# A gated long-convolution block with a ternary FFN: work moved from VectorE to ScalarE and GpSimd, loads in more pieces, new orders

## What was changed

- ScalarE adds the skip tap to the taps and issues their write to device memory; the first context piece is now issued by SyncE, not ScalarE. The loads are cut into 15 pieces instead of 12 and reordered, the gate weight ahead of the wait for the written taps.
- The first norm of tiles 0 to 3 moves from GpSimd to ScalarE (as scale and shift, the shift formed on VectorE); tiles 4 to 7 stay.
- The negated mean of the second norm is gone (ScalarE forms mean minus x, and the inverse scale has the sign). The gate scale goes to ScalarE and the output scale to GpSimd; the up scale is divided out of the hidden quantisation, so `us` and `hrec` go and a `floor` column, formed on ScalarE, replaces the constant.
- The hidden rounding of tile 3 goes to GpSimd. Tile 7's is halved: maximum in two parts and a join, the first half rounded and copied by ScalarE, the second rounded by GpSimd, transposed into the gate's bank and copied by VectorE.
- `add_skip` reads the anti-identity from PSUM, where TensorE transposes it. The warming matmuls go from 22 to 15.
- The call lists of all five engines are in a new order.

```diff
-    POOL_ROUNDS = (4, 5, 6, 7)
-    TOEP_GROUPS = ((0, 2), (2, 4), (4, 8), (8, 16))
-    K_GROUPS = ((0, 1), (1, 3), (3, 8))
-    X_GROUPS = ((0, 2), (2, 8))
+    POOL_ROUNDS = (3, 4, 5, 6)
+    POOL_NORMS = (4, 5, 6, 7)
+    TOEP_GROUPS = ((0, 2), (2, 4), (4, 6), (6, 10), (10, 16))
+    K_GROUPS = ((0, 1), (1, 3), (3, 5), (5, 8))
+    X_GROUPS = ((0, 2), (2, 4), (4, 8))
...
             load_x(0)
+            load_k(0)
+            load_first_toep()
             load_k(1)
             load_x(1)
-            sp.wait_ge(s_tapsd, 1)
-            sp.dma_start(taps_dram, taps_sb[:, 0:P + L]).then_inc(s_tapsw, 16)
             load_weight(0, w_gate)
             sp.wait_ge(s_tapsw, 16)
+            load_toep(2)
             load_toep(1)
+            load_x(2)
             load_k(2)
             load_weight(1, w_up)
-            load_toep(2)
+            load_toep(3)
+            load_toep(4)
             load_weight(2, w_down)
-            load_toep(3)
+            load_k(3)
...
+            def round_second_half(t):
+                pool.wait_ge(s_hinv, t + 1)
+                h = hid[:, t % HID_RING, HF:F]
+                nc.gpsimd.tensor_scalar(h, h, hinv[:, t:t + 1], MAGIC, ALU.mult, ALU.add).then_inc(s_hrl, 1)
+            def out_scale(t):
+                pool.wait_ge(s_hs, t + 1)
+                pool.wait_ge(s_dsc, 1)
+                nc.gpsimd.tensor_scalar(os_[:, t:t + 1], hs[:, t:t + 1], xs[:, t:t + 1], dscale[:], ALU.mult,
+                                        ALU.mult).then_inc(s_os, 1)
...
+            def apply_first(t):
+                act.wait_ge(s_nb1, t + 1)
+                if t >= 2:
+                    act.wait_ge(s_qp, t - 1)
+                nc.scalar.activation(xn[:, t % 2], x_sb[:, t], ACT.Identity, bias=shift1[:, t:t + 1],
+                                     scale=rstd1[:, t:t + 1]).then_inc(s_xn, 1)
             def centre(t):
-                act.wait_ge(s_nm, t + 1)
+                act.wait_ge(s_mv2, t + 1)
...
-                                     bias=negmean[:, t:t + 1]).then_inc(s_center, 1)
+                                     bias=mv2[:, t, 0:1], scale=-1.0).then_inc(s_center, 1)
+            def gate_scale(t):
+                act.wait_ge(s_xs, t + 1)
+                act.wait_ge(s_w127, 1)
+                nc.scalar.activation(gs[:, t:t + 1], wsc127[:, 0:1], ACT.Copy, scale=xs[:, t:t + 1]).then_inc(s_gs, 1)
+            def hidden_floor(t):
+                act.wait_ge(s_xrec, t + 1)
+                act.wait_ge(s_wfl, 1)
+                nc.scalar.activation(floor[:, t:t + 1], wfloor[:], ACT.Copy, scale=xrec[:, t:t + 1]).then_inc(s_floor, 1)
...
+            def add_taps():
+                act.wait_ge(s_taps, 16)
+                nc.scalar.activation(taps_sb[:, L - 1:L], taps_sb[:, L - 1:L], ACT.Identity,
+                                     bias=taps_sb[:, P + L:P + L + 1]).then_inc(s_tapsd, 1)
+                act.wait_ge(s_tapsd, 1)
+                act.dma_start(taps_dram, taps_sb[:, 0:P + L]).then_inc(s_tapsw, 16)
...
+            def shift_first(t):
+                dve.wait_ge(s_rs1, t + 1)
+                nc.vector.tensor_scalar(shift1[:, t:t + 1], mv1[:, t, 0:1], rstd1[:, t:t + 1], -1.0, ALU.mult,
+                                        ALU.mult).then_inc(s_nb1, 1)
-                nc.vector.tensor_scalar(negmean[:, t:t + 1], mv2[:, t, 0:1], -1.0, None, ALU.mult).then_inc(s_nm, 1)
-            def gate_up_scales(t):
-                dve.wait_ge(s_xs, t + 1)
-                dve.wait_ge(s_w127, 2)
-                nc.vector.tensor_scalar(gs[:, t:t + 1], xs[:, t:t + 1], wsc127[:, 0:1], None, ALU.mult).then_inc(s_gs, 1)
-                nc.vector.tensor_scalar(us[:, t:t + 1], xs[:, t:t + 1], wsc127[:, 1:2], None, ALU.mult).then_inc(s_gs, 1)
+            def hidden_max_part(t, f):
+                dve.wait_ge(s_hid, NF * t + f + 1)
+                nc.vector.tensor_reduce(hmp[:, f:f + 1], hid[:, t % HID_RING, f * FW:(f + 1) * FW], AX_X, ALU.max,
+                                        apply_absolute_value=True).then_inc(s_hmp, 1)
+            def hidden_max_join(t):
+                dve.wait_ge(s_hmp, NF)
+                nc.vector.tensor_scalar(hm[:, t:t + 1], hmp[:, 0:1], hmp[:, 1:2], None, ALU.max).then_inc(s_hm, 1)
             def hidden_scale(t):
                 dve.wait_ge(s_hm, t + 1)
-                dve.wait_ge(s_gs, 2 * (t + 1))
-                nc.vector.tensor_scalar(hs[:, t:t + 1], hm[:, t:t + 1], us[:, t:t + 1], Q_EPS, ALU.mult,
-                                        ALU.max).then_inc(s_hs, 1)
+                dve.wait_ge(s_floor, t + 1)
+                nc.vector.tensor_scalar(hs[:, t:t + 1], hm[:, t:t + 1], floor[:, t:t + 1], 1.0 / 127, ALU.max,
+                                        ALU.mult).then_inc(s_hs, 1)
             def hidden_invert(t):
                 dve.wait_ge(s_hs, t + 1)
-                nc.vector.reciprocal(hrec[:, t:t + 1], hs[:, t:t + 1]).then_inc(s_hrec, 1)
-            def hidden_inverse(t):
-                dve.wait_ge(s_hrec, t + 1)
-                nc.vector.tensor_scalar(hinv[:, t:t + 1], hrec[:, t:t + 1], us[:, t:t + 1], 127.0, ALU.mult,
-                                        ALU.mult).then_inc(s_hinv, 1)
-            def out_scale(t):
-                dve.wait_ge(s_dsc, 1)
-                nc.vector.tensor_scalar(os_[:, t:t + 1], hs[:, t:t + 1], dscale[:], None, ALU.mult).then_inc(s_os, 1)
+                nc.vector.reciprocal(hinv[:, t:t + 1], hs[:, t:t + 1]).then_inc(s_hinv, 1)
+            def copy_second_half(t):
+                dve.wait_ge(s_hpb, 1)
+                dve.wait_ge(s_y, t - 1)
+                nc.vector.tensor_scalar(hqT[:, t % 2, FT // 2:FT].rearrange("p f t -> p (f t)"), gateh[:, 0:HF], -HALF,
+                                        None, ALU.add).then_inc(s_hTb, 1)
...
-                dve.wait_ge(s_ident, 1)
-                nc.vector.scalar_tensor_tensor(out=toep[:, h, P:L], in0=anti[:], scalar=cst[:, h:h + 1],
+                dve.wait_ge(s_anti, 1)
+                nc.vector.scalar_tensor_tensor(out=toep[:, h, P:L], in0=tr[:, 0:P], scalar=cst[:, h:h + 1],
```

More of the change, by code:

```diff
@@ L135, in gated_block @@
         trh = tr[:].bitcast(F16)
+        gateh = gate[:].bitcast(F16)
         mixed = acc[:, 0:L]
@@ L338, in _ @@
             wrap(1)
+            rstd_first(4, 4)
+            rstd_second(0)
             apply_first(4)
@@ L344, in _ @@
             rstd_second(1)
-            apply_first(5)
             halve(3, 0)
             halve(3, 1)
+            apply_first(5)
             wrap(3)
             pairs(5)
+            apply_first(6)
             rstd_second(2)
-            apply_first(6)
+            pairs(6)
+            rstd_second(3)
+            apply_first(7)
             halve(4, 0)
-            rstd_second(3)
             halve(4, 1)
             wrap(4)
-            pairs(6)
-            apply_first(7)
+            pairs(7)
             halve(5, 0)
+            out_scale(0)
             halve(5, 1)
             wrap(5)
+            halve(6, 0)
             rstd_second(4)
-            pairs(7)
-            halve(6, 0)
             halve(6, 1)
@@ L367, in _ @@
             rstd_second(5)
+            out_scale(1)
+            out_scale(2)
             halve(7, 1)
+            rstd_second(6)
             wrap(7)
-            rstd_second(6)
+            round_hidden(3)
+            out_scale(3)
             rstd_second(7)
             round_hidden(4)
+            out_scale(4)
+            out_scale(5)
             round_hidden(5)
             round_hidden(6)
-            round_hidden(7)
+            out_scale(6)
+            round_second_half(7)
+            out_scale(7)
         @block.scalar
@@ L442, in copy_hidden, with round_first_half, copy_first_half @@
                                      bias=-HALF).then_inc(s_hT, 1)
+            def round_first_half(t):
+                act.wait_ge(s_hinv, t + 1)
+                h = hid[:, t % HID_RING, 0:HF]
+                nc.scalar.activation(h, h, ACT.Identity, bias=magicc[:], scale=hinv[:, t:t + 1]).then_inc(s_hr, 1)
+            def copy_first_half(t):
+                act.wait_ge(s_hp, t + 1)
+                act.wait_ge(s_y, t - 1)
+                nc.scalar.activation(hqT[:, t % 2, 0:FT // 2].rearrange("p f t -> p (f t)"), trh[:, 0:HF], ACT.Copy,
+                                     bias=-HALF).then_inc(s_hT, 1)
+            def add_taps():
[4 more added lines that the diff above has]
+                act.dma_start(taps_dram, taps_sb[:, 0:P + L]).then_inc(s_tapsw, 16)
             act.wait_ge(s_set, 3)
@@ L447, in _ @@
             nc.scalar.activation(tg[:], cst[:, H:H + 2], ACT.Tanh).then_inc(s_tg, 1)
+            add_taps()
+            apply_first(0)
             copy_q(0)
+            apply_first(1)
             sum_abs(0)
             copy_q(1)
-            sum_abs(1)
-            centre(0)
+            apply_first(2)
+            apply_first(3)
             round_weight(0)
             copy_q(2)
+            sum_abs(1)
+            copy_q(3)
```

(353 more changed lines are left out.)

144 lines of the change are left out of this document (64 added, 80 removed).

## The computation

```python
kv  = einsum('bhil,bhjl->bijhl', k, v)             # 8x8 pairs of channels in a head
y   = irfft(rfft(kv, 2L) * rfft(ssm_kernel, 2L))[..., :L]   # causal convolution along l
out = y + kv * D                                   # skip tap
out = einsum('bijhl,bhil->bjhl', out, q)           # q = layernorm(x)
x   = x + tanh(g_xattn) * out
h   = layernorm(x)
h   = sigmoid(bitlinear(h, w_gate)) * bitlinear(h, w_up)     # d_ff = 1024
x   = x + tanh(g_ffn) * bitlinear(h, w_down)
# bitlinear: activation rounded to 255 steps of its row's maximum,
# weight rounded to -1, 0, 1 times its mean magnitude
```

## Where the time went without the edit

| | |
|---|---|
| time, median of 3 (lowest to highest) | 97.94 us (97.28 to 99.69) |
| profiled execution: its time, span | 97.14 us, 95.0 us |
| PE busy | 75.8 us (80%) |
| VectorE (DVE) busy | 72.4 us (76%), 233 instructions |
| GpSimd (POOL) busy | 58.7 us (62%), 67 instructions |
| ScalarE (ACT) busy | 55.6 us (59%), 83 instructions |
| mean granted TensorE clock | 0.974 |

### Its profile

The page is one execution under the profiler, slowest core; times in us unless marked ns, Lnnn a source line. Parts: engine busy times, 40 slices in busy tenths (PEclk is TensorE's granted clock), DMA queues, the critical chain, the costliest instruction groups (busy, mean ns, idle before and its releaser), DMA issues.

```text
span 95.0 us, 1500 instructions
## 1 busy us (share of the span) xinstructions
PE 75.8 (80%) x450; PEld 52.2 (55%) x450; DVE 72.4 (76%) x233; ACT 55.6 (59%) x83; POOL 58.7 (62%) x67
## 2 busy tenths in 40 slices
PE   5994671399992998979899999979799878974640
PEld 5994340257851865857576676827355454642420
DVE  0009997906965969895999999999999999989210
ACT  1500002731679970499559988689899978464130
POOL 6509759958779999999999986662211040431400
PEclk9999999859999999999999999999999999999996
DMA  1795069899993000000000000000001111010111
GB/s 36 158 405 216 0 141 353 297 429 398 430 354 122 7 0 0 0 0 0 3 0 0 3 7 0 0 0 3 0 0 62 55 55 55 0 55 0 58 52 55
DMA packets 4503, 9.05 MB, mean 95 GB/s; under 512 B 496, under 2 KB 3472, under 8 KB 4112
## 3 DMA queue, kind: packets, MB, share of 16 engines
q1 hardware_dynamic: 4176, 8.74, 25.8%
q10 hardware_dynamic: 320, 0.23, 0.8%
HBM read 7.90 MB, written 1.07 MB: 94 GB/s over the span
## 4 chain that ended last, share of the span: by engine, by line
DVE 27%; POOL 22%; issue 17%; DMA 14%; PE 13%; ACT 2%; POOLq 1%; ACTq 0%; DVEq 0%
POOL prod L296 8%; DVE hid L622 8%; DMA kT<-ctx 6%; DMA toep<-taps_dram 6%; DVE prod L551 4%; POOL kk L218 3%; POOL prod L301 3%; POOL xn L308 3%; DVE taps_sb L657 2%; PE conv L873 2%; DVE back L553 2%; POOL rstd L289 2%; ACT hqT L441 2%; PE acc L941 2%; PE conv L874 2%
## 5 line engine op out<-in xcount | busy, mean ns | idle before, releaser
L218 POOL TENSOR_TENSOR kk<-kT 128x1280 f32<-128x1280 f32 (+1 forms) x8 | 18.1, 2270 | 4.2 <-DMA kT<-ctx 4.2
L551 DVE TENSOR_TENSOR prod<-qT,conv 128x640 f32<-128x640 f32 x16 | 13.1, 817 | 7.1 <-PE conv L875 5.1
L296 POOL TENSOR_TENSOR prod<-prod,back 128x384 f32<-128x384 f32 x16 | 15.7, 992 | 1.8 <-DVE back L553 1.7
L873 PE MATMUL conv<-kk,toep 128*128 128x320 f32 x32 | 12.5, 475 | 3.7 <-DVE toep L664 2.1
L430 ACT ACTIVATE sig<-gate,gs 128x512 f32<-128x512 f32 x16 | 10.9, 683 | 4.3 <-PE gate L912 4.3
L317 POOL TENSOR_SCALAR hid<-hid,hinv 128x1024 f32<-128x1024 f32 x4 | 4.5, 1116 | 13.2 <-DVE hinv L642 13.2
L874 PE MATMUL conv<-kk,toep 128*128 128x320 f32 x32 | 11.8, 452 | 0.0
L875 PE MATMUL conv<-kk,toep 128*128 128x320 f32 x32 | 11.7, 449 | 0.0
L923 PE MATMUL up<-wint,xqT 128*128 128x512 bf16 x32 | 9.6, 381 | 2.4 <-DVE hid L622 2.4
L622 DVE TENSOR_TENSOR hid<-up,sig 128x512 f32<-128x512 f32 x16 | 10.9, 682 | 0.7 <-PE up L923 0.7
L441 ACT ACTIVATE hqT<-tr 128x1024 bf16<-128x1024 f16 x8 | 8.1, 1017 | 5.5 <-PE tr L933 5.5
(11 more groups left out here) (71 smaller groups left out, 147.4 us busy)
## 6 DMA issues: line engine op xcount, KB each, us to landing
wraw<-w_gate SPq DMA_DIRECT2D x1, 1024.0 KB, 5.6
wraw<-w_up SPq DMA_DIRECT2D x1, 1024.0 KB, 9.5
wraw<-w_down SPq DMA_DIRECT2D x1, 1024.0 KB, 12.5
toep<-taps_dram SPq DMA_DIRECT2D x1, 1024.0 KB, 15.0
out<-y_sb SPq DMA_DIRECT2D x8, 128.0 KB, 1.9
kT<-ctx SPq DMA_DIRECT2D x1, 960.0 KB, 7.6
x_sb<-x SPq DMA_DIRECT2D x1, 768.0 KB, 7.7
toep<-taps_dram SPq DMA_DIRECT2D x1, 512.0 KB, 10.5
```

The source lines that it names most:

```text
L218: return eng.tensor_tensor(o, rows_of(k, WRAP, n, (0, OFFS), (1, HD)), rows_of(k, WRAP, n, (1, OFFS), (1, HD)), ALU.mult)
L296: nc.gpsimd.tensor_tensor(lo[:, 1:1 + BACK], lo[:, 1:1 + BACK], hi[:, :, :, 0:HD], ALU.add).then_inc(s_half, 1)
L551: nc.vector.tensor_tensor(rows_of(forward, GH * HD, nr, (ROWS * HD, OFFS), (1, HD)), rows_of(q, GH * WRAP, nr, (1, OFFS), (1, HD)), z, ALU ...
L873: nc.tensor.matmul(first, same, pairs[0], start=True, stop=True)
```

## A guess before measuring

The bound was taken to move from the taps' way through memory to GpSimd (30 to 50 us), VectorE (50 to 84 us), then the last tile's serial tail. 98 - 2.5 - 3 - 1.5 = 91, put at 91.5 us; range 88 to 96.

## Measured

| | before | after |
|---|---|---|
| time, median (lowest to highest) | 97.95 us (97.28 to 99.69), 4 runs | 86.0 us (85.53 to 86.64), 4 runs |
| span of the profiled execution | 95.0 us | 83.7 us |
| VectorE busy, instructions | 72.4 us, 233 | 66.4 us, 196 |
| ScalarE busy, instructions | 55.6 us, 83 | 60.4 us, 104 |
| GpSimd busy, instructions | 58.7 us, 67 | 60.0 us, 73 |

Some executions of a kernel are slow ones, at a lower clock, so every ratio and every difference between kernels here is taken from the fast executions alone, while the medians are over all.

The account below looks back on a forecast made before the run.

Parts of the forecast that it names:

- the middle: From about 50 to 84 us, with VectorE full: small operations taken off it, about 4 us gross, net 3 us.
- ScalarE gives back about 1 us: Between 50 and 84 us: ScalarE, with 1.2 us in ten free, takes two small operations a tile, losing about 1 us.
- The start: Kernel's beginning, taps' way through memory: addition to ScalarE, gate weight loaded earlier, GpSimd rid of four normalisations; 2.5 us earlier.
- the pause: Transfer pause before 11 us, which the gate weight's load was to fill; counted within the 2.5 us at the kernel's beginning.
- The tail: Last tile's serial end: half of the last copy, rounding and maximum overlap, less a join and a copy; 1.5 us.
- The norms moved to ScalarE: Kernel's beginning: GpSimd, rid of four normalisations of 0.55 us each, can use the 2.5 us earlier start.
- The strongest way to the other side: ScalarE, in order and nearly full, holds up query copies and sigmoids; gains before the last tile vanish, 98.5 us.

## Review

### Why the prediction was wrong

The main cause of the 12 us is the new orders of the engines' call lists, which the forecast took to be worth nothing or a small loss. Put on the old work alone, with the loads in their old pieces, they took the kernel from 97.96 to 92.32 us (this includes the anti-identity read from PSUM, which was not tried alone); the load pieces in order of need made that 90.64. Taking the small scale operations off VectorE was the second cause: with them put back in the changed kernel the time went from 86.0 to 90.46 us.

- **The step that failed: the middle, forecast at 3 us net, was 6.9, and what the new orders win there was put at nothing.** The middle is the stretch from VectorE's first product of the third head to the end of the last hidden product. The forecast priced only the instructions taken off VectorE between 50 and 84 us, and took the stretch before as GpSimd's, 9.8 to 9.9 of 10 us busy. But VectorE idled 7.2 of the 30 us between 20 and 50 us, mostly waiting in its own list for convolutions and query copies, while the first FFN tile could have run. The new orders start the first hidden product at 36.5 us instead of 49.0 (at 38.2 with all the old work and the old load pieces) and leave VectorE 1.3 us idle in those 30. With new orders and load pieces on the old work the middle is 60.8 us instead of 63.6 and VectorE's idle time in it 2.4 instead of 6.0; with the work moved as well the middle is 56.7 and the idle time 1.8. So by the traces 2.8 of the 6.9 us come with the orders and load pieces, and 4.1 with the moved work.
- **"ScalarE gives back about 1 us": in the new orders it did not.** The columns, that is the small scale operations taken off VectorE, were forecast at 4 us gross, 3 net. In the new orders they are worth 4.5 (90.46 us with them put back, 86.0 without). In the old orders the same edit brought 1.3 us, with the products still waiting 7.3 us for convolutions and copies. The tiny operations on ScalarE took 0.29 us and not 0.20, and on GpSimd 0.34. The size of this term depends on the order around it.
- **The start, forecast at 2.5 us, was 2.9, but for another reason.** The forecast read 2.20 us as VectorE's time for a one-element addition and credited ScalarE. It was a wait: VectorE's addition, with both inputs in SBUF, ended with GpSimd's pair products at 11.28 us. Moving it to ScalarE does avoid that wait (95.54 us in the old orders, 2.4 less), but so does a better place in VectorE's list: there it took 0.33 us, and the third head was convolved at 15.10 us, as early as with ScalarE (15.28). In the changed kernel ScalarE is done with it at 5.76 us, but the write of the taps, issued behind the gate weight's load, takes 4.82 us instead of 1.51, a term that the forecast left out when it let the gate weight fill the pause. The Trainium skill, SBUF — State Buffer, section "SBUF: two separate sides", says that a VectorE operation with two SBUF inputs and a GpSimd operation that reads SBUF exclude each other for the whole instruction, and the trace agrees.
- **The tail, forecast at 1.5 us, was 1.5** between the last hidden product and the last sum (6.9 to 5.4 us). Halving the last tile was not tried alone. The tail is 6.9 us with the new orders on the old work and 5.7 in the changed kernel with only the columns put back, so the halving is the larger part of it there; with the moved work in the old orders, norms left out, it is 6.3.
- **The norms moved to ScalarE** were credited within the start. Put back on GpSimd in the changed kernel they cost 0.8 us at most (86.84 against 86.0 us), which is within the spread of the two kernels' executions. Placed in ScalarE's old list right before the query copies they made the kernel 3.8 us slower (98.76 against 95.01 us): the norms of tiles 1 and 2 then stood behind operations on the gate weight of 1.92 and 2.08 us.
- **The strongest way to the other side** named for the forecast, ScalarE holding up the queries, is real in the old orders, as those 98.76 us show, and is what the new list avoids: ScalarE puts the norms of tiles 2 and 3 at 13.75 us, ahead of the weight's rounding.

All the work without the new orders came to 98.76 us and the new orders without the work to 90.64, together 86.0. The parts are therefore not additive, and the forecast, which added prices of single operations to an order it left as it was, could not reach the result.

### What to carry to other kernels

When one engine is full in a stretch, look at the idle time of the engine that is full in the next: if it could take later work there, the order of its list can be worth more than its instructions. Here instructions taken off paid in full only once its gaps were closed (4.5 us against 1.3). Work moved to another in-order engine is priced by what stands ahead of it in that list. A tiny operation with a duration of microseconds can be a wait, so look for what ends at the same moment before moving it.

### What was not expected of the hardware

- VectorE operations with two SBUF inputs stretched until GpSimd's running product ended: 16 elements took 2.26 us and 0.33 us in another place, 128x128 took 1.34, 2.07 and, with one input in PSUM or GpSimd idle, 0.32 to 0.35 us.
- The write of 24 KB of taps took 1.51 us in the kernel before (DMA share 0.07 meanwhile) and 4.82 us in the changed one (0.80), where the gate weight's 1 MB had been issued before it. The other kernels fall in the same two sets: 1.5 to 1.7 us in the three others that issue the write ahead of the gate weight, 4.5 to 5.0 us in the five others that issue it behind. In the slow set it is also ScalarE that issues the write, and in the fast set SyncE, so which of the two does it was not separated.
- TensorE's granted clock fell in the convolution of the third head, where the matmul pairs took 1.43 us against 0.78: 0.59 of full speed between 15.28 and 19.22 us, so mostly the lower of its two levels (1.2 GHz), after TensorE had idled 3.6 us for the Toeplitz load; before, it was 0.55 between 18.57 and 22.16 us. It was full again in both afterwards, so this cost both about the same.
